# The first loads of the two projection stages and the wait for the relative-position table

**Profiler page.** One profiled execution on the slowest core, in us unless ns is written; L12 is line 12 of the kernel. 1 busy time (PEld: TensorE's weight loads), 2 busy tenths in 40 slices (PEclk: granted clock), 3 DMA queues, 4 the chain that ended last, 5 costly groups with the idle time before them and its releaser, 6 DMA issues. The chain is left out here.

```text
span 3296.4 us, 63752 instructions
## 1 busy us (share of the span) xinstructions
PE 2920.3 (89%) x17818; PEld 1143.0 (35%) x17818; DVE 2435.6 (74%) x4430; ACT 1848.9 (56%) x2379; POOL 1058.2 (32%) x1714
## 2 busy tenths in 40 slices
PE   4887899999999999996997999999999999871787
PEld 2665122222222222224652222222222222360666
DVE  3553898999999999943646999999999999441221
ACT  2443266677767776773440677777777777610332
POOL 0011333333333333313232332222233332155665
PEclk9777699999999999997996999999999999965777
DMA  4777545554455544524654522222222222350111
GB/s 80 224 229 205 106 100 100 111 102 99 99 105 109 103 100 99 106 54 123 196 164 110 115 75 71 74 74 73 74 77 74 70 71 63 101 84 9 56 56 36
DMA packets 222364, 327.92 MB, mean 99 GB/s; under 512 B 63820, under 2 KB 150550, under 8 KB 217650
## 3 DMA queue, kind: packets, MB, share of 16 engines
q0 software_dynamic: 79488, 202.00, 27.3%
q1 hardware_dynamic: 142772, 124.60, 14.3%
HBM read 217.71 MB, written 109.19 MB: 99 GB/s over the span
## 5 line engine op out<-in xcount | busy, mean ns | idle before, releaser
L458 ACT ACTIVATE a_probs<-a_psS 128x1024 f32<-128x1024 f32 x1536 | 1488.4, 1021 | 745.1 <-PE a_psS L371 740.6
L503 DVE TENSOR_REDUCE h_halfmax<-a_psR 128x1 f32<-128x512 f32 x1536 | 980.0, 685 | 76.0 <-PE a_psR L353 66.7
L503 DVE TENSOR_REDUCE a_halfmax<-a_psR 128x1 f32<-128x512 f32 x1536 | 984.3, 685 | 66.9 <-PE a_psR L353 57.9
L371 PE MATMUL a_psS<-a_qrows,a_krows 121*128 121x512 f16 (+1 forms) x3072 | 805.5, 384 | 44.4 <-DMA a_qrows<-relh 39.9
L382 PE MATMUL a_psO<-a_probs,a_v 128*32 128x512 f32 x6144 | 825.3, 609 | 1.2 <-ACT a_probs L458 1.2
L353 PE MATMUL a_psR<-h_kmax,h_qmax 64*128 64x512 f16 x1536 | 358.0, 405 | 43.8 <-POOL h_ident L39 43.0
L371 PEld LDWEIGHTS a_psS<-a_qrows,a_krows 121*128 121x128 f16 (+1 forms) x3072 | 242.3, 98 | 418.4 <-issue 163.3
L353 PE MATMUL a_psR<-a_kmax,a_qmax 64*128 64x512 f16 x1536 | 326.2, 394 | 1.8 <-DVE a_halfmax L503 1.4
L353 PEld LDWEIGHTS a_psR<-h_kmax,h_qmax 64*128 64x128 f16 x1536 | 81.9, 93 | 541.9 <-DVE h_halfmax L503 471.0
L353 PEld LDWEIGHTS a_psR<-a_kmax,a_qmax 64*128 64x128 f16 x1536 | 78.9, 93 | 492.1 <-DVE a_halfmax L503 460.6
L185 POOL DMA_DIRECT2D a_qrows<-qk x240 | 123.7, 516 | 265.0 <-PE a_psO L382 262.3
(11 more groups left out here) (185 smaller groups left out, 2739.2 us busy)
## 6 DMA issues: line engine op xcount, KB each, us to landing
a_qrows<-qk POOLq DMA_DIRECT2D x240, 128.0 KB, 4.2
qk<-p_half SPq DMA_DIRECT2D x96, 256.0 KB, 3.3
a_qrows<-rel POOLq DMA_DIRECT2D x96, 256.0 KB, 4.2
a_v<-v POOLq DMA_DIRECT2D x96, 256.0 KB, 3.1
a_krows<-qk POOLq DMA_DIRECT2D x168, 128.0 KB, 4.4
v<-p_v SPq DMA_DIRECT2D x36, 512.0 KB, 5.7
relh<-p_rel SPq DMA_DIRECT2D x48, 256.0 KB
attn<-a_out SPq DMA_DIRECT2D x96, 128.0 KB, 2.3
```

Source lines behind the costliest of these rows:

```text
L371: mm = nc.tensor.matmul(psS[:, (2 * n + j) % 4, :], K[buf][:, h, keys], A[buf][kt % NA][:, h, queries], start=True, stop=True)
L458: nc.scalar.activation(PT[:, blk % 2, 2 * pair:2 * pair + 2, :], psS[:, b0:b0 + 2, :], ACT.Exp, scale=scale).then_inc(exped, 1)
L503: nc.vector.tensor_reduce(mx[:, unit, half:half + 1], psR[:, slot, :], AX.X, ALU.max)\
```

**Old kernel.**

| what | value |
|---|---|
| time, median of 3 executions | 3294.94 us (3293.85 to 3307.67) |
| the profiled execution: its own time | 3298.04 us |
| the profiled execution: span | 3296.4 us |
| PE busy | 2920.3 us (89%) |
| DVE busy | 2435.6 us (74%) |
| ACT busy | 1848.9 us (56%) |
| POOL busy | 1058.2 us (32%) |
| DMA, all queues | 327.92 MB, mean 99 GB/s |
| granted TensorE clock, mean | 0.905 of full speed |

**Task.**

```python
x = x + _L0_conv_ref(_gn(x), ...)      # group norm, qkv, attention with relative positions, projection
t = _to_tokens(x)                      # 8 x 1024 tokens of 192 channels
t = t + _L1_attn_ref(_ln_t(t), ...)    # layer norm, q, k, v, attention
t = t + _L1_ffn_ref(_ln_t(t), ...)     # 16 experts, each token goes to one

# inside _L0_conv_ref
qkv = x.reshape(B, L, C) @ qkv_w + qkv_b
attn = jnp.einsum('bhqd,bhkd->bhqk', q * scale, k)
rel_h = jnp.einsum('bnhwd,hkd->bnhwk', rq, Rh)     # Rh, Rw: rows of the table of relative positions
rel_w = jnp.einsum('bnhwd,wkd->bnhwk', rq, Rw)
```

**Change tried.** The 16 transfers of the table count on a semaphore of their own, `tload`; ScalarE alone waits for it, before it makes the first half of the table. GpSimd's wait for `wload` goes from ahead of its loop to the place in the second stage where it uses the bias `BP`. VectorE's wait for `wload` and its half of the table come behind the first group norm. TensorE waits for both halves of the table only before the first multiplication with them.

```diff
--- before.py
+++ after.py
@@ -592,6 +592,7 @@
 
 
         wload = sem("wload")
+        tload = sem("tload")
         preset = sem("preset")
         xload = sem("xload")
         xnorm = sem("xnorm")
@@ -652,7 +653,7 @@
             x2st = head.xst
         LAG = 12
         PIECES = 4 if first else NT
-        NW = 16 * (6 + (1 + 2 * GH * 2 if first else 2))
+        NW = 16 * (6 + (1 if first else 2))
 
         def rel_views(g, half, hw, x0, bank):
 
@@ -710,7 +711,7 @@
                         for hw in range(2):
                             row = 64 * r + HD * h
                             with nc.allow_non_contiguous_dma(reason="a small table, once"):
-                                sp.dma_start(RT[row:row + HD, hw, :, h], W["relT"][hw]).then_inc(wload, 16)
+                                sp.dma_start(RT[row:row + HD, hw, :, h], W["relT"][hw]).then_inc(tload, 16)
             else:
                 sp.dma_start(WP[:], W["proj_w"].rearrange("(c p) n -> p c n", p=CC)).then_inc(wload, 16)
                 sp.dma_start(BP[:, :], W["proj_b"].rearrange("(o n) -> o n", o=1).to_broadcast([P, C]))\
@@ -763,7 +764,6 @@
                 nc.gpsimd.memset(RT[:, :, :, :], 0.0).then_inc(preset, 1)
             else:
                 make_identity(nc, pool, ident, made)
-            pool.wait_ge(wload, NW)
             pool.wait_ge(preset, 3 if first else 2)
             with pool.Fori(0, ROUNDS) as j:
                 if first:
@@ -786,6 +786,7 @@
                     pool.dma_start(X[:, :, :], IN[bass.ds(j * PAIR, PAIR), :].rearrange("(t p) c -> p t c", p=P))\
                         .then_inc(xload, 16)
 
+                    pool.wait_ge(wload, NW)
                     pool.wait_ge(xload, j * 16 + 16)
                     nc.gpsimd.tensor_tensor(X[:, :, :], X[:, :, :], BP[:, :].rearrange("p (o c) -> p o c", o=1)
                                             .to_broadcast([P, NT, C]), ALU.add).then_inc(xb, 1)
@@ -802,9 +803,7 @@
         @block.tensor
         def _(pe):
             pe.wait_ge(wload, NW)
-            if first:
-                pe.wait_ge(split, 2)
-            else:
+            if not first:
                 pe.wait_ge(made, 2)
 
             def group_mean(n, j, src):
@@ -881,6 +880,7 @@
                 if first:
                     for n in range(0, NR, 2):
                         if n == 0:
+                            pe.wait_ge(split, 2)
                             pe.wait_ge(hi, j * NCH + 1)
                             pe.wait_ge(lo, j * NCH + 2)
                         if n == 2 * NR // NG:
@@ -920,6 +920,7 @@
             nc.scalar.sem_inc(qf, 2)
             act.wait_ge(wload, NW)
             if first:
+                act.wait_ge(tload, 16 * 2 * GH * 2)
                 nc.scalar.copy(RTS[0][:, :, :, :], RT[:, :, :, :]).then_inc(split, 1)
             if not first:
                 nc.scalar.sem_inc(ots, 2)
@@ -975,12 +976,7 @@
                 nc.vector.sem_inc(rlo, 4)
             else:
                 nc.vector.sem_inc(x2, 4)
-            dve.wait_ge(wload, NW)
             dve.wait_ge(preset, 3 if first else 2)
-            if first:
-                dve.wait_ge(split, 1)
-                nc.vector.tensor_tensor(RTS[1][:, :, :, :], RT[:, :, :, :], RTS[0][:, :, :, :], ALU.subtract)\
-                    .then_inc(split, 1)
 
             def link(j, n, ins):
                 ins.then_inc(dchain, 1)
@@ -1100,6 +1096,10 @@
                 group_moments(0)
                 group_variance(0)
                 group_norm(0)
+                dve.wait_ge(split, 1)
+                nc.vector.tensor_tensor(RTS[1][:, :, :, :], RT[:, :, :, :], RTS[0][:, :, :, :], ALU.subtract)\
+                    .then_inc(split, 1)
+            dve.wait_ge(wload, NW)
             with dve.Fori(0, ROUNDS - 1) as j:
                 round_of(j, False)
             round_of(ROUNDS - 1, True)
```

**Forecast.** The prediction took the serial chain from the late x load to the first matmul as the bound, with everything behind starting from it. 3294.9 - 12.5 (first stage) - 0 (second stage) = 3282.4 us; predicted 3282.5, range 3275 to 3291.

**Effect.** Run time stayed within half a per cent, down by 0.44%.

The changed kernel took 3279.93 us (median of 22 executions, 3270.96 to 3299.58), the kernel before, timed beside it, 3293.9 us (median of 22, 3282.45 to 3312.61). The ratio is 0.9956, with a 95% interval of 0.9942 to 0.9971: 0.44% less, about 14.5 us, between 9.6 and 19.1 us. The profiled execution took 3279.85 us, its span is 3278.2 us.

A forecast was written before the change was run, and what follows sets the result against it.

The forecast's parts named there:

- only waits stood ahead of the first matmul: First stage: serial chain, x asked for at 24.12 us, VectorE gets it at 33.76, first projection matmul 10.58 us later.
- the request would move to 8.6 us: First stage: GpSimd waits only for presets, the last over at 7.48 us; x asked for 15.5 us earlier.
- the table's transfers beside it would stretch the load by 2 to 4 us: First stage: x load, 9.6 us on quiet queues, shares 53% busy DMA engines; x there near 21 us.
- the sum would be 12.5 us, at 3282.5 us: Whole kernel: 12.5 us from x near 21 instead of 33.76 us, 0 from the second stage; 0.38%.
- the table might come some us later without harm: First stage: ScalarE wanted only some 14 us behind x; VectorE's half costs 0.7 us where it waits anyway.
- the second stage would gain nothing: Second projection stage: GpSimd's first load at 1493.99 us is released by ScalarE's count behind the unchanged weights wait; 0 us.
- a lower clock in the attention stages could give the gain back: Attention stages: shifted start meets a lower granted clock, about 3300 us; strongest way to slower, no chance of its own given.

**Why the prediction was right, and what the load's contention measured.**

The change made the kernel 0.44% faster (ratio 0.9956, 0.9942 to 0.9971). The cause is the first load of x in the first projection stage: it no longer waits for the table of relative positions, which 16 transfers bring one element at a time, and VectorE and TensorE no longer stand at that table when x arrives. The load was asked for at 8.57 us instead of 24.12, VectorE had x at 19.83 us instead of 33.76, and the first projection matmul stood at 30.39 us instead of 44.34, 13.95 us earlier. With the load alone put back behind the table and every other moved wait kept, that matmul returned to 44.19 us and the kernel to the time of before (ratio 0.999, 0.9973 to 1.0007).

Point by point:

- That only waits stood ahead of the first matmul, and that the whole program starts from it: right. The stretch from x to that matmul kept its 10.6 us, and the gain of 13.95 us at that matmul is inside the interval of the gain in the whole time, 9.6 to 19.1 us. It was still there 1400 us later: the three traces in which that matmul stood near 44 us reached the second projection stage at 1480.40 to 1483.97 us, the three in which it stood at 30 to 31 us at 1464.00 to 1467.39.
- That the request would move to 8.6 us, held by VectorE's memset until 7.48 us: right, 8.57 us, 15.55 us earlier.
- That the table's transfers beside it would stretch the load by 2 to 4 us: right in kind, and rather large. From the request to VectorE's start the load took 11.26 us instead of 9.64, 1.6 us more, and 9.51 us with the table's transfers left out, which makes 1.75 us. A second trace of the same first stage, from a kernel in which only a count of the second stage was raised earlier, has 12.28 us, 2.6 us more; a third, in which x was asked for 1.12 us later behind the weights, has 10.87 us. Without the table beside it the load took 9.42 to 9.64 us in three traces, so the stretch was 1.2 to 2.9 us where 2 to 4 were forecast. The Trainium skill's page "DMA: Bandwidth & Descriptors", section "Queues, rings and completion order", says that each DMA engine takes turns between its queues, packet by packet. These traces fit it: x, on its own queue, passed through a backlog of small packets and gave up less than 3 us. The estimate had put 3 us on the engines' being 53% busy with the table alone.
- That the sum would be 12.5 us, at 3282.5 us: the only term that was off is the contention above. With 1.6 us in its place the sum is 13.9 us, what this trace shows; the second trace of the same first stage, with its matmul at 31.43 us, shows 12.9 us. The interval of the whole gain, 9.6 to 19.1 us, can't part 12.5 us from 14, so it is partly luck that the total came within 2.6 us.
- That the table might come some us later without harm: right, but closer than the prediction made it sound. ScalarE got the table at 30.20 us instead of 23.05. It was done with its half at 32.10 us and had its first projection output at 34.21, behind x by 14.38 us as the prediction had said: 2.11 us of slack. In the second trace of the same first stage the table came at 32.38 us and the slack was 0.95 us. VectorE's half took its 0.68 us at 32.14 us and then VectorE sat idle 8.95 us until the second piece of x.
- That the second stage would gain nothing, since ScalarE raises the count that GpSimd waits for behind its own wait for the weights: right. The stage's first transpose stood 19.02 us behind its first instruction, against 18.97 before. With the count raised ahead of that wait the first load came 2.2 us earlier and the first transpose 2.0 us earlier, so this was the wait that held them; VectorE, behind the x load and the bias, started only 0.13 us earlier in that trace.
- That a lower clock in the attention stages could give the gain back: it did not in the median, and did in single executions. Of the changed kernel's 22 executions the four with the lowest mean granted clock, 0.903 and 0.904, took 3295.86 to 3299.58 us, the two with the highest, 0.908, 3270.96 and 3271.46 us. The kernel before had such executions too: in 23 of its executions the six at 0.903 and 0.904 took 3301.83 to 3313.37 us. So the change did not bring the low clock on more often. In the two profiled executions the clock's mean was 0.906 after and 0.905 before, and PE was busy 2922.2 and 2920.3 us.

Two halves of the change are worthless alone. With the early x load alone in the kernel before, VectorE still waited for its part of the table, which the early load had itself delayed, and the first matmul stood at 43.85 us (ratio 0.9995, 0.9973 to 1.0016). With the waits of the other engines moved but x still asked for behind the table, the kernel took the time of before. The weights themselves were never the obstacle: with x asked for behind the seven weight transfers the first matmul stood at 31.12 us, among the 30.39 and 31.43 us of the two traces that do not wait for them. How the second half parts between VectorE's wait and TensorE's is not measured, as they were only moved together.

The two profiled executions differ by 18.2 us in span, 4.3 us more than at the first matmul. The changed kernel's own executions spread over 28.6 us, and like kernels reached the second projection stage up to 3.6 us apart, so no cause is read from that difference.

**What to carry to other kernels.**

One semaphore for everything that is loaded at the start makes the large load on the critical path wait for the slowest small one; give the slow one its own count, and wait for it where it is used. Then follow every engine of the chain: a load that comes early is worth nothing if the engine that uses it first stands at the old wait, and a wait removed in one place can live on in a count that another engine raises behind the same wait. Before such an overlap is made, see how much slack the delayed transfer's user has: here it was 2.11 us in one trace and 0.95 us in another of the same code.

**What the runs showed of the hardware.**

- The table's 16 small transfers were asked for within 12.47 and 12.51 us alone (two traces), but within 19.68 to 21.77 us beside x (four traces): asking is itself slowed. The tile view of the table shows that one of the 16 requests took 6830 ns, where the longest before took 901 ns; in the other three traces beside x the longest took 4997 to 8057 ns. First the changed kernel's line (nanoseconds: shortest, median, longest), then that of the kernel before:

```profile
L714 SPq DMA_DIRECT2D p_relT<-in_relT x16: 654/756/6830, 7.5 to 26.2; - x16
```

```profile
L713 SPq DMA_DIRECT2D p_relT<-in_relT x16: 654/726/901, 7.5 to 19.1; - x16
```

- So the sharing was uneven: the large load lost 1.6 us, the small transfers 7.15 us (ScalarE had the table at 30.20 us instead of 23.05). In the second trace of the same first stage it was 2.6 and 9.3 us.
- The packets of the first 36 us, in the DMA view, first of the kernel before with the early x load as its only change, then of the changed kernel without the table's transfers: 17120 packets under 512 B against 736. The 16,384 between them go with 16 transfers of 16 rows of 63 single elements, 16,128 in all, and 16 more for each transfer. The Trainium skill's page "DMA: Bandwidth & Descriptors", section "Rules for kernel authors", says that a strided last dimension becomes one descriptor for each element; these counts agree with it but for the 16 more.

```profile
DMA packets 17952, 2.32 MB, mean 64 GB/s; under 512 B 17120, under 2 KB 17760, under 8 KB 17760
```

```profile
DMA packets 1683, 3.19 MB, mean 89 GB/s; under 512 B 736, under 2 KB 1376, under 8 KB 1376
```

- ScalarE's load of its function table (1.28 us) had stood at 1.01 us, ahead of all waits. With the separate wait it stands at 30.20 us, behind the wait for the table of relative positions, and its 1.28 us are gone from the slack there. The kernel before:

```profile
1.01 1.28 ACT L923 ACT_TABLE_LOAD   x1 [1.01 <-PEq L1809]
```
